# A delta-rule scan on eight cores: when the input loads of a later chunk may be issued

## The edit

One threshold in `load(c)`. For supers c with c - 2 >= 8, that is c = 10 to 15, the loads wait for `z_mm[g]` to reach c - 2, where they waited for c - 1. The count c - 2 is reached by `z_start(c - 2, g)`, which reads the buffer `c % 2` that `load(c)` overwrites; the count c - 1 by `z_start(c - 1, g)`, which reads the other buffer. The other waits stay as they are.

```diff
                     sp.wait_ge(x_mm, xf_no(c - 2, GR - 1) + 1)
                     sp.wait_ge(t_mm, kt_no(c - 2, GR - 1) + 1)
                     if is_q(c - 2):
                         for g in range(GR):
-                            sp.wait_ge(z_mm[g], c - 1)
+                            sp.wait_ge(z_mm[g], c - 2)
                 for dst, src in ((k, k_d), (a, a_d)):
```

## The computation

```
x = x + 0.5 * ffn(layernorm(x))           # weights are lut[idx], 16 values
x = x + attn(layernorm(x))                # gated delta rule, 16 heads, 128 x 128 state per head
x = x + 0.5 * ffn(layernorm(x))

# attn: q, k, v = silu(depthwise conv of projections); a, beta = sigmoid(projections)
def step(S, inp):
    q_t, k_t, v_t, a_t, b_t = inp
    sk = einsum('ndq,nq->nd', S, k_t)
    err = sk - v_t
    S = S * a_t[:, :, None] - (b_t[:, None] * err)[:, :, None] * k_t[:, None, :]
    o_t = einsum('ndq,nq->nd', S, q_t)
    return (S, o_t)
```

## Where the time went without the edit

| | |
|---|---|
| three runs | 1145.81, 1148.69, 1210.4 us; median 1148.69 us |
| profiled execution, its own time | 1145.61 us |
| its span, slowest core (5) | 1143.9 us (cores 1123.1 to 1143.9) |
| mean granted TensorE clock, core 5 | 0.925 |
| busy, share of the span | PE 83%, DVE 76%, POOL 59%, ACT 49% |
| queue of the sync engine (q1) | 138.55 MB, 39.8% of 16 engines |

### Its profile

One profiled execution on the slowest core, in us unless ns is written; L12 is line 12 of the kernel. 1 busy time (PEld: TensorE's weight loads), 2 busy tenths in 40 slices (PEclk: granted clock), 3 DMA queues, 4 the chain that ended last, 5 costly groups with the idle time before them and its releaser, 6 DMA issues. The chain is left out here.

```text
span 1143.9 us, 16067 instructions; the slowest of 8 cores (1123.1 to 1143.9 us)
## 1 busy us (share of the span) xinstructions
PE 953.1 (83%) x4497; PEld 608.0 (53%) x4497; DVE 865.7 (76%) x2279; ACT 556.3 (49%) x1513; POOL 675.8 (59%) x751
## 2 busy tenths in 40 slices
PE   1678777779999994588889888898878988888998
PEld 1223232258888884155556555555644655456484
DVE  4999999768888885689996898888887787754110
ACT  4988888346665562355554555443443343212110
POOL 6577768245445550667784669958898797521000
PEclk9987879889999998699995999999998999788999
DMA  3522231122938655755544346456555644039100
GB/s 92 165 85 100 69 106 65 47 73 93 266 129 222 179 154 160 220 118 170 157 149 145 118 140 224 170 157 185 173 178 158 185 155 130 31 136 346 56 1 18
DMA packets 117320, 157.93 MB, mean 138 GB/s; under 512 B 5760, under 2 KB 96992, under 8 KB 111856
## 3 DMA queue, kind: packets, MB, share of 16 engines
q1 hardware_dynamic: 115216, 138.55, 39.8%
q10 hardware_dynamic: 2016, 18.35, 4.9%
HBM read 129.97 MB, written 26.92 MB: 137 GB/s over the span
## 5 line engine op out<-in xcount | busy, mean ns | idle before, releaser
L1315 ACT ACTIVATE sc_X<-sc_pX,sc_mask 64x16 f32<-64x16 f32 (+4 forms) x768 | 138.7, 274 | 95.5 <-PE sc_pC L1176 92.3
L245 POOL TENSOR_SCALAR f_lev<-f_m,f_less,f_half_of 128x1024 uint16<-128x1024 int32 (+2 forms) x102 | 143.8, 1460 | 63.5 <-DVE f_m L357 63.5
L546 POOL TENSOR_TENSOR pr_wl<-ab_w,pr_wh 128x512 fp32r<-128x512 f32 x80 | 103.3, 1302 | 96.4 <-ACT pr_wh L618 96.4
L1237 PE MATMUL sc_pW<-sc_busy 128*128 128x512 bf16 x480 | 141.8, 406 | 15.8 <-POOL sc_mask_t L1027 15.8
L271 PE MATMUL f_pgu<-f_xnT,f_lev 128*128 128x512 f32 (+1 forms) x176 | 100.6, 737 | 35.0 <-DVE f_lev L380 35.0
L723 DVE SCALAR_TENSOR_TENSOR pr_y<-pr_pp,pr_cw,pr_y 128x511 f32<-128x511 f32 (+1 forms) x144 | 95.0, 660 | 30.9 <-ACT pr_y L645 27.5
L593 PE MATMUL pr_pp<-pr_xh,pr_wl 128*128 128x512 f32 (+2 forms) x320 | 114.3, 357 | 0.0
L593 PE MATMUL pr_pp<-pr_xh,pr_wh 128*128 128x512 f32 (+2 forms) x320 | 111.1, 347 | 0.0
L593 PE MATMUL pr_pp<-pr_xl,pr_wh 128*128 128x512 f32 (+2 forms) x320 | 111.0, 347 | 0.0
L320 ACT ACTIVATE f_lev<-f_m,f_half_of,f_less 128x1024 uint16<-128x1024 int32 (+2 forms) x68 | 92.5, 1462 | 0.1
L271 PEld LDWEIGHTS f_pgu<-f_xnT,f_lev 128*128 128x128 f32 (+1 forms) x176 | 40.4, 235 | 94.8 <-issue 62.8
(11 more groups left out here) (217 smaller groups left out, 2362.7 us busy)
## 6 DMA issues: line engine op xcount, KB each, us to landing
sc_Gr<-gk_d SPq DMA_DIRECT2D x64, 448.0 KB, 8.5
ab_w<-in_W ACTq DMA_DIRECT2D x14, 1280.0 KB, 6.2
sc_Gq<-gq_d SPq DMA_DIRECT2D x8, 2048.0 KB, 7.7
sc_Ab<-al_d SPq DMA_DIRECT2D x14, 1024.0 KB, 4.7
sc_b<-b_d SPq DMA_DIRECT2D x16, 512.0 KB, 6.3
f_idx<-in_idx SPq DMA_DIRECT2D x15, 512.0 KB, 4.3
ou_gu<-gu_d SPq DMA_DIRECT2D x1, 5504.0 KB, 38.9
gu_d<-f_lev SPq DMA_DIRECT2D x10, 512.0 KB, 2.9
```

The source lines that it names most:

```text
L245: pool.tensor_scalar(words[:, h::2], m0[u][:, 0:w], less[:, j, h:h + 1], half_of[:, j, 0, h:h + 1], ALU.mult, ALU.add).then_inc(side_done, 1)
L546: pool.tensor_tensor(wl[h % 2][:, i, :, :], w[h % 2][:, i, :, :], wh[h % 2][:, i, :, :].bitcast(F32), ALU.subtract)\
L1237: pe.matmul(pW[:, :], busy[:, 0:P], busy[:, :], start=True, stop=True)
L1315: ins = act.activation(dst[..., n, :], src[..., n, :], ACT.Copy, scale=mask_[:, n:n + 1])
```

## Timing with the edit

Change in run time: -0.57%.

| | before | after |
|---|---|---|
| median of 21 runs each | 1151.7 us | 1143.61 us |
| ratio, with 95% interval | | 0.9943 [0.9922, 0.9964] |
| profiled execution, its own time | 1145.61 us | 1143.57 us |
| span of the slowest core | 1143.9 us | 1141.8 us |
| six supers with queries, mean of eight cores | 228.4 us | 224.7 us |

A forecast was written before the change was run, and what follows sets the result against it. In supers with queries, one chain through vector, tensor and scalar engines was taken to bound the scan, the load wait beside it. From 1148.7 us, about 3 us saved gave 1145.7, set at 1145 us, range 1139 to 1151.

The forecast's parts named there:

- ceiling of 5.1 us: Idle time of cross products behind kx and the keys, all query supers: 5.1 us, the most the change could bring.
- Freed earlier, GpSimd would stand there instead: Behind the keys, GpSimd would only wait for the vector engine's last copy at 870.26 us, despite idling 3.92 us before.
- The direct wait: Cross products opening each new super wait for kx and the keys; shortening this was to save about 3 us.
- About 8 us earlier each: Six loads, supers 10 to 15, would each start about 8 us earlier, after cross_super instead of the second z product.
- The way to a slower end, shared DMA engines: Earlier loads could delay the query Gram load, 2.32 us in six supers, giving about 1163 us; slower by over 2%: 0.01.

## Afterwards

### Why the prediction was right in its range and wrong in its main step

The prediction said 1145 us, 3 us or so under the kernel before, with a ceiling of 5.1 us from the waits of the cross products. Measured were 1143.61 us and a ratio of 0.9943 [0.9922, 0.9964], that is 4 to 9 us saved. The time lies in the range, in part by luck: the forecast started from 1148.7 us, the median of three runs, where that of 21 is 1151.7, and the saving was about 6.6 us instead of 3, so the two misses offset each other. The way there does not hold.

**The main cause.** GpSimd gets its keys product for a later super done about 3 us earlier, and everything behind it moves up. Its KF product (2.85 us), which used to start 2.1 us ahead of the vector engine's state decay and so still ran beside it, now starts 4.8 us ahead and is over in time; the decay is on the chain of the scan, and it had been held up until the KF product ended. The two overlapped by 1 us or more in 25 of 48 supers before and in 4 after. The stretch of the super with the decay in it, from the third block's first W to the last block's first WF (W and WF are the decayed solutions that the tensor engine takes over), went from 10.32 to 9.68 us in the mean, 3.8 us per core over the six supers in which the changed wait acts; that stage of six supers shrank by 3.7 us (228.4 to 224.7 us, mean of eight cores). With the loads, kx and keys left early and GpSimd alone held back behind its keys product, 34 of 48 overlapped, that stretch was 10.68 us and the stage 227.6 us: most of the gain went.

**"Freed earlier, GpSimd would stand there instead": this step failed.** The prediction held that GpSimd, done with its keys, would only wait for the vector engine's last copy of the super, at 870.26 us, and put what its earlier start brings at nothing. It was a misreading of a row. The copy at 870.26 us is not the last copy of the old super; it is the first of the new one. The timeline of the kernel before (core 5) shows the last one, and GpSimd's waiting work, around it:

```profile
858.99 6.20 POOL L1057 TENSOR_TENSOR sc_Gq<-sc_Gq,sc_Dp 128x448 f32<-128x448 f32 x7
...
864.34 0.21 DVE L1429 COPY sc_r<-sc_pC 128x64 f32<-128x64 f32 x1
864.48 0.20 DVE L1437 TENSOR_TENSOR sc_WF<-sc_DE,sc_pC 128x64 f32<-128x64 f32 x1
...
869.10 1.27 POOL L889 TENSOR_TENSOR sc_kbq<-sc_k,sc_b 128x512 f32<-128x512 f32 x1 [3.92 <-DMA sc_kbq<-q_d]
```

L1437 behind the copy at 864.34 writes WF, which only the last block of a super does at that line; the copy at 870.26 is followed by a W, a first block. So from 865.2 us on nothing but the load held GpSimd, and its whole 3.92 us were time that a load could give back to everything behind it.

**The direct wait: right in kind, too large in the sum.** About 3 us were put on the cross products that open each super and wait for kx and the keys. Ahead of them, the time from the last block's second WF to that product fell from 7.18 to 7.04 us, 0.8 us per core over six supers; their own wait for kx and the keys fell from 1.65 to 0.72 us per core. The ceiling of 5.1 us was read on one core, and it was a ceiling on this term, not on the change.

**"About 8 us earlier each": 6.6 us at the issue, 3.1 us at the keys.** The super that was read is a long one: the loads went out 8.1 us behind the end of cross_super there, 6.6 to 7.2 us in the mean of the cores, and 0.3 us behind it with the change. They now go out while the 2 MB query Gram load is under way, with the Gram loads of the next super close behind. The median from issue to landing rose from 8.1 to 13.9 us for the queries and from 7.2 to 9.3 us for that Gram load.

**The way to a slower end, shared DMA engines.** The prediction gave it little weight. The sharing came about, as far as the longer landings show it. GpSimd waited 5.8 us per core in the six supers for the query Gram before and 21.1 us after, since it came earlier and the data later, but its wait for the loads fell from 29.0 to 9.1 us. The sum is less waiting, 30.2 us instead of 34.8, and the stage became shorter and not longer.

**What stays open.** In one execution a stage mean of eight cores is only good to about 1.3 us, so the split of 3.8 and 0.8 us is one of size, not to the tenth; the two add up to more than 3.7 us, as the other stretches were 0.9 us longer per core. The clock is not behind the gain: a core's stage was 0.43 us longer for each microsecond at the lower clock level, and the cores spent 13.2 us of the stage there with the change and 11.5 us before. The size for the whole kernel is less sure than its mechanism: by the ratio it is 6.6 us, where the stage of the mean core shrank by 3.7 us and the slowest core of the two traces by 2.1 us, and another ten executions of the same change gave a ratio of 0.9987 [0.9937, 1.0038]. Holding GpSimd back moves everything behind the keys and not the KF product alone. Moving the KF product alone, behind the small products, gave no clean second proof: it met the decay in other supers, or the small product for WF (L1464), which rose from 6.8 to 9.4 and 9.8 us per core.

### What to carry to other kernels

When an engine beside the critical path is freed earlier, ask which of its long instructions moves, and what that one ran beside: GpSimd and the vector engine hold each other up, and here a 2.85 us instruction that started 2 to 3 us sooner against the decay was worth more (3.8 us) than the wait that was removed (0.8 us). An instruction on a chain engine whose longest duration is far over its median is the sign to look for in the trace before: the state decay had 4.20 against 1.53 us on the slowest core. Before reasoning from "the last copy", name the iteration that a row belongs to by its neighbours.

### What the runs showed of the hardware

A state decay of the vector engine (two SBUF inputs, 128x1024 f32) took 1.47 us in the mean without the KF product beside it and 3.47 us when they ran together for over 2 us. The engines took turns by whole instructions. Over all eight traces a decay was issued 244 times while a KF product ran; 225 of these decays ended 1.1 us behind the end of the KF product, wherever in it they had been issued. In 14 other cases the decay came first, and then the KF product took 3.83 to 3.92 us instead of 2.85.

A waiting vector instruction can be passed by further ones of GpSimd, which happened in 16 of the 244 cases. In the kernel before, core 5, the decay was issued at 851.38 us and KF ended at 853.69; GpSimd's next product ended at 854.50 after its usual 0.84 us, and the decay at 855.58, 1.08 us behind that one; GpSimd's product at 854.47, a kind that took 0.65 us at 876.96 us in the kernel with GpSimd held behind the keys (core 2), took 1.59 us there.

The Trainium skill, page "SBUF — State Buffer", section "SBUF: two separate sides", says that GpSimd and a vector instruction with two SBUF inputs share a pair of ports under an exclusive lock that is held for a whole instruction; these rows agree. A short instruction can pay as much as a long one: 0.35 us became 3.06 us for the product for WF.
